# Two projections as one moving operand of 512 columns, and three turns in 64-row halves, in a two-layer graph network on one core

## The chip, the cores and the metric

The kernel runs on one core of one Trainium2 chip. The metric is device time in microseconds (us) of one execution.

## The reference

For each of 32 graphs `x` (256 tokens by 256 features) there are two layers, both added to their input. `adj` is one 256 by 256 matrix of zeros and ones for all graphs.

```
h  = relu(layernorm(x))
q, k, v = h @ Wq.T + bq, h @ Wk.T + bk, h @ Wv.T + bv          # 8 heads of 32
s  = where(adj == 0, -inf, q @ k.T / sqrt(32))                 # per head, 256 x 256
x  = x + (softmax(s) @ v) @ Wo.T + bo
h  = relu(layernorm(x))
mi, mj = h @ Wi.T, h @ Wj.T                                    # W = [Wi | Wj]
x  = x + deg * (mi + b) + adj @ mj                             # deg: row sums of adj
```

## The kernel before

All weights stay in SBUF. A graph's 256 tokens lie as TT = 2 blocks of 128 partitions, its 256 features as FC = 2 blocks. The dense products are taken in three passes: each fp32 operand is split into a high part, written by ScalarE as fp32r (functions ending in `_hi`), and the rest, which VectorE forms (`_lo`); `by_feature` and `by_token` then multiply high by high, high by low and low by high, 12 matmuls of 256 moving columns for a product of 256 by 256 by 256. Softmax runs per head: VectorE adds the mask and takes row minima of the negated scores (`row_minima`, L381), ScalarE makes the exponentials and their sums (`exps`, L290), TensorE turns the probabilities two heads at a time (`turn_probs` u = 0 to 3, L645), ScalarE copies them out of PSUM (`copy_probs`, L299), TensorE weighs V with them (`weigh`, L657). The reciprocal row sums are widened to 32 columns a head (`denominators`), turned (`turn_denominators`, L666), copied (`copy_denominators`, L329) and multiplied in (`normalise`).

There are three ways of using the TensorE array: whole matmuls of 128 rows; 64-row halves, in `turn_probs` alone, whose two halves run side by side into two PSUM banks (16 instructions of 64 moving columns for two heads); and 32-row or 32-column quarters, in `scores` (L624) and `weigh`. `turn`, which turns the normalised input (`turn_input`, L576), the middle rows (`turn_hidden`, L576 too), and `turn_denominators` use whole 128 by 128 transposes, four each. The second layer's two products are `neighbours` (Wj, 12 matmuls into bank 1) and `own` (Wi, 12 into bank 4); `aggregate` (L702) is `adj @ mj`, `project_out` (L569) the product with Wo.

Graphs are pipelined in software. Each engine has its own program, whose `step` lists its tasks in an order written out by hand; `at(-k)` means the graph that entered k steps ago. `pipeline` runs the steps for the first 8 graphs as straight code, then a loop with two steps a turn, then the rest as straight code; AHEAD = 3 steps lie before the first graph and BEHIND = 4 after the last. TensorE's order in a step is: `turn_probs` 2, `project_v`, `scores` of the first four heads, `turn_denominators`, `turn_probs` 3, `turn_input`, `turn_hidden`, `weigh` 0, `scores` of the other four, `weigh` 1, `project_q`, `neighbours`, `own`, `project_out`, `project_k`, `aggregate`, `turn_probs` 0 and 1. Every task waits on semaphores of other engines: for its operands, and in `bank_read` for the readers of what its PSUM bank held before. GpSimd normalises (`norm_1`, `norm_2`, after `rsqrt_1`, `rsqrt_2`) and makes three additions or subtractions; SyncE issues all DMAs: the input twice (`load_x` for the layer norm, `load_residual`) and the store. The tiles of a graph are double-buffered, but for SM, PR, PT and RS.

Of the kernel before, what the change touches and what calls it, by code (L numbers as in the profile page):

```python
# [5 lines left out]
F32 = mybir.dt.float32  # L6
# [11 lines left out]
def graph_layers(nc, x, qk_weights, other_weights, biases, bias_rows, adjacency, ident, out):  # L18
# [13 lines left out]
    with ExitStack() as ctx:  # L32
# [13 lines left out]
        weights = [sb(f"w_{n}", [P, 2, FC, D], F32R) for n in ("q", "k", "v", "o", "i", "j")]  # L46
        wq, wk, wv, wo, wi, wj = weights
# [16 lines left out]
        def two(name, shape, dt=F32):  # L64
# [7 lines left out]
        HT = two("HT", [P, 2, FC, N], F32R)  # L72
# [4 lines left out]
        SM = sb("SM", [P, H, TT, N])  # L77
        PR = sb("PR", [P, H, TT, N])
# [5 lines left out]
        PT = sb("PT", [P, H // 2, 2, 2 * N])  # L84
# [10 lines left out]
        MIB = two("MIB", [P, TT, D])  # L95
        OUT = two("OUT", [P, TT, D])
# [10 lines left out]
        q_mm, k_mm, v_mm, s_mm, t_mm, o_mm, y_mm, gt_mm, mi_mm = (  # L107
            sem(n) for n in ("q_mm", "k_mm", "v_mm", "s_mm", "t_mm", "o_mm", "y_mm", "gt_mm", "mi_mm"))
        mj_mm, a_mm, ht_mm, r_mm, hthi_ok, qhi_ok, khi_ok, exp_ok, pt_ok = (
            sem(n) for n in ("mj_mm", "a_mm", "ht_mm", "r_mm", "hthi_ok", "qhi_ok", "khi_ok", "exp_ok", "pt_ok"))  # L110
        othi_ok, gthi_ok, mjhi_ok, r_ok, st1_ok, ht_ok, qlo_ok, klo_ok, v_ok = (
            sem(n) for n in ("othi_ok", "gthi_ok", "mjhi_ok", "r_ok", "st1_ok", "ht_ok", "qlo_ok", "klo_ok", "v_ok"))
        min_ok, rd_ok, of_ok, x1_ok, st2_ok, gt_ok, mj_ok, mib_ok, out_ok = (
            sem(n) for n in ("min_ok", "rd_ok", "of_ok", "x1_ok", "st2_ok", "gt_ok", "mj_ok", "mib_ok", "out_ok"))
        dve_bn1, dve_bn2, dve_rd, dve_passed, pool_passed, rs1_ok, xn1_ok, xb_ok, ot_ok = (
            sem(n) for n in ("dve_bn1", "dve_bn2", "dve_rd", "dve_passed", "pool_passed", "rs1_ok", "xn1_ok", "xb_ok", "ot_ok"))
        rs2_ok, xn2_ok, x1b_ok, pe_passed, dve_mv1, dve_mv2 = (
            sem(n) for n in ("rs2_ok", "xn2_ok", "x1b_ok", "pe_passed", "dve_mv1", "dve_mv2"))
# [7 lines left out]
        AHEAD, BEHIND = 3, 4  # L126
# [9 lines left out]
        def pipeline(eng, step):  # L136
# [6 lines left out]
            first = 8  # L143
# [23 lines left out]
        def _(sp):  # L167
# [23 lines left out]
            def store(n, half, p):  # L191
                sp.wait_ge(out_ok, n + 1)
                sp.dma_start(out_t[n], OUT[p][:]).then_inc(stored[p], N_DMA)
# [12 lines left out]
        def _(pool):  # L206
# [29 lines left out]
            def rsqrt_2(n, half, p):  # L236
                pool.wait_ge(st2_ok, n + 1)
                pool.tensor_tensor(rs2[p][:], ve2[p][:], minus_half[:], ALU.pow).then_inc(rs2_ok, 1)  # L238
# [19 lines left out]
            def step(at):  # L258
                run(rsqrt_2, at(-4))
                run(norm_2, at(-4))  # L260
                run(rsqrt_1, at(+0))
                run(add_out_bias, at(-3))
                run(norm_1, at(+0))
                run(attended_lo, at(-3))
                run(add_deg_bias, at(-3))
# [5 lines left out]
        def _(act):  # L271
# [11 lines left out]
            def exps(n, half, p, h):  # L283
                act.wait_ge(min_ok, H * n + h + 1)

                wait(act, t_mm, H // 2 * (n - 1) + h // 2 + 1)
                if h == 0:
                    wait(act, rd_ok, n - 1)
                for t in range(TT):
                    last = act.activation(PR[:, h, t], SM[:, h, t], ACT.Exp, scale=-1.0,  # L290
                                          bias=MN[p][:, h, t:t + 1], accum_out=DEN[p][:, h, t:t + 1])
                last.then_inc(exp_ok, 1)

            def copy_probs(n, half, p, u):
                if u % 2 == 0:

                    wait(act, o_mm, FC * (n - 1) + u // 2 + 1)
                act.wait_ge(t_mm, H // 2 * n + u + 1)
                act.activation(PT[:, u], T_ps[u].rearrange("p g h n -> p g (h n)"), ACT.Copy).then_inc(pt_ok, 1)  # L299

            def input_hi(n, half, p):
# [3 lines left out]
                act.activation(HT[p][:, 0], HT_ps, ACT.Relu).then_inc(hthi_ok, 1)  # L305
# [19 lines left out]
            def copy_denominators(n, half, p):  # L325
# [3 lines left out]
                act.activation(RS[:], R_ps, ACT.Copy).then_inc(r_ok, 1)  # L329
# [7 lines left out]
            def hidden_hi(n, half, p):  # L337
                act.wait_ge(gt_mm, n + 1)

                wait(act, mi_mm, n - 1)  # L340
                act.activation(GT[p][:, 0], GT_ps, ACT.Relu).then_inc(gthi_ok, 1)

            def neighbours_hi(n, half, p):
                act.wait_ge(mj_mm, n + 1)
# [4 lines left out]
            def step(at):  # L349
                run(exps, at(-3), 5)  # L350
                run(exps, at(-3), 6)
                run(exps, at(-3), 7)
                run(k_hi, at(-2))
                run(copy_probs, at(-3), 0)
                run(copy_probs, at(-3), 1)
                run(copy_probs, at(-3), 2)
                run(copy_denominators, at(-3))
                run(copy_probs, at(-3), 3)
# [402 lines left out]
```

## Time and profile before

| | |
|---|---|
| median of 3 runs | 604.53 us (603.29 to 607.27) |
| the profiled execution's own time | 603.58 us |
| its span, first to last instruction | 601.3 us |
| granted TensorE clock, mean | 0.985 of full speed |
| busy: TensorE / ScalarE / VectorE / GpSimd | 576.8 / 510.2 / 498.0 / 327.6 us |

PE is TensorE's matmuls, PEld its weight loads, DVE VectorE, ACT ScalarE, POOL GpSimd, SP SyncE. Matmuls are pipelined and their ends are modelled, so that an engine shown as busy need not be at its peak. The span leaves out 2.3 us of the execution's own time.

### The profile page before, as it was taken

The numbers are of one execution on the slowest core, as the hardware profiler recorded it, in microseconds if no ns is written. First come the engines' busy times: TensorE is split into PE (matmuls) and PEld (weight loads), VectorE is DVE, ScalarE is ACT, GpSimd is POOL, SyncE is SP. The second block draws the span as 40 slices with busy tenths as digits, with TensorE's granted clock in tenths as the row PEclk, the third lists the DMA queues.
The fourth block names the chain that finished last, engine by engine and source line by source line (L and its number), as shares of the span: only waits on it lengthen the run. The fifth ranks groups of instructions, "written<-read, shape, count | busy, mean of one in ns | idle before, by whom it ended". The sixth has DMA issues, their size and how long they took to land.

```text
span 601.3 us, 22133 instructions
## 1 busy us (share of the span) xinstructions
PE 576.8 (96%) x7600; PEld 504.6 (84%) x7600; DVE 498.0 (83%) x1871; ACT 510.2 (85%) x1447; POOL 327.6 (54%) x293
## 2 busy tenths in 40 slices
PE   7679999999999999999999999999999999999965
PEld 7658899888888988888998888898888889988854
DVE  5868888988888898888889888888988888888841
ACT  2789888998888899888889988889998888899840
POOL 5226655556656555665655566665556656553451
PEclk9889999999999999999999999999999999999996
DMA  7110111111111101111110111111011111100110
GB/s 232 45 38 19 40 53 55 34 40 56 52 39 48 52 29 40 52 52 39 49 52 26 43 52 52 36 51 52 23 47 52 54 42 50 38 18 21 38 37 35
DMA packets 28685, 28.33 MB, mean 47 GB/s; under 512 B 1760, under 2 KB 28512, under 8 KB 28640
## 3 DMA queue, kind: packets, MB, share of 16 engines
q1 hardware_dynamic: 28640, 27.73, 14.7%
q8 instruction: 28, 0.46, 0.3%
q14 instruction: 17, 0.14, 0.1%
HBM read 19.34 MB, written 8.39 MB: 46 GB/s over the span
## 4 chain that ended last, share of the span: by engine, by line
PE 92%; DVE 3%; issue 1%; ACT 1%; DMA 1%; POOL 0%; POOLq 0%; SPq 0%; DVEq 0%
PE banks L569 31%; PE banks L562 16%; PE banks L645 12%; PE banks L657 11%; PE banks L624 10%; PE banks L576 5%; PE banks L702 5%; PE banks L666 3%; DMA bias_cols<-in_biases 1%; ACT PR L290 1%; DVE bn L398 0%; DVE K L392 0%; DVE SM L381 0%; DVE X L494 0%; POOLq L32 0%
## 5 line engine op out<-in xcount | busy, mean ns | idle before, releaser
L290 ACT ACTIVATE PR<-SM,MN 128x256 f32<-128x256 f32 x512 | 253.1, 505 | 0.0
L381 DVE CUSTOM_DVE_ANT_0 SM<-banks,mask 128x256 f32<-128x256 f32 x512 | 185.5, 419 | 16.1 <-PE banks L624 15.8
L299 ACT ACTIVATE PT<-banks 128x1024 f32<-128x1024 f32 x128 | 124.2, 1026 | 13.7 <-PE banks L645 12.3
L256 POOL TENSOR_TENSOR X1B<-X,deg_bias 128x512 f32<-128x512 f32 x32 | 41.3, 1289 | 127.4 <-DVE X L494 127.4
L290 ACT ACTIVATION_READ_ACCUMULATOR PR<-SM,MN 128x1 f32 x512 | 100.9, 197 | 0.0
L233 POOL TENSOR_TENSOR OT<-OF,OT 128x512 fp32r<-128x512 f32 x32 | 41.3, 1290 | 101.7 <-ACT OT L335 101.7
L246 POOL TENSOR_SCALAR XN<-X,mv,rs 128x256 f32<-128x256 f32 x64 | 82.1, 1287 | 8.1 <-POOL rs L238 8.1
L645 PE MATMUL banks<-idn,PR 64*128 64x64 f32 x2048 | 79.7, 226 | 0.2
L645 PEld LDWEIGHTS banks<-idn,PR 64*128 64x128 f32 x2048 | 70.0, 139 | 11.1 <-issue 6.0
L220 POOL TENSOR_SCALAR XN<-X,mv,rs 128x256 f32<-128x256 f32 x64 | 77.8, 1224 | 0.7 <-POOL rs L212 0.7
L624 PEld LDWEIGHTS banks<-K,Q 32*128 32x128 f32 x1536 | 50.6, 186 | 22.2 <-issue 15.6
L657 PE MATMUL banks<-PT,V 128*32 128x256 f32 x1024 | 68.3, 385 | 0.0
L624 PE MATMUL banks<-K,Q 32*128 32x256 f32 x1536 | 63.6, 296 | 4.9 <-issue 3.0
L562 PEld LDWEIGHTS banks<-HT,w_q 128*128 128x128 f32 x384 | 47.2, 192 | 14.9 <-issue 14.8
L569 PE MATMUL banks<-w_v,HT 128*128 128x256 f32 x384 | 53.4, 287 | 2.6 <-DVE w_v L443 2.6
L562 PE MATMUL banks<-HT,w_q 128*128 128x256 f32 x384 | 53.5, 290 | 2.2 <-DVE HT L387 2.2
L329 ACT ACTIVATE RS<-banks 128x512 f32<-128x512 f32 x32 | 19.1, 598 | 40.9 <-PE banks L666 40.9
L569 PE MATMUL banks<-w_j,GT 128*128 128x256 f32 x384 | 52.2, 286 | 1.5 <-DVE GT L387 1.4
L569 PE MATMUL banks<-w_i,GT 128*128 128x256 f32 x384 | 51.9, 285 | 0.0
L569 PE MATMUL banks<-w_o,OT 128*128 128x256 f32 x384 | 50.5, 281 | 1.4 <-issue 1.4
L398 DVE BATCH_NORM_STATS2 bn<-X 128x6 f32<-128x256 f32 x128 | 48.0, 417 | 4.6 <-DMA X<-in_x 3.5
L569 PEld LDWEIGHTS banks<-w_v,HT 128*128 128x128 f32 x384 | 46.9, 188 | 4.9 <-DVE w_v L443 2.8
(64 smaller groups left out, 1013.1 us busy)
## 6 DMA issues: line engine op xcount, KB each, us to landing
X<-in_x SPq DMA_DIRECT2D x32, 256.0 KB, 2.6
XB<-in_x SPq DMA_DIRECT2D x32, 256.0 KB, 2.8
out<-OUT SPq DMA_DIRECT2D x32, 256.0 KB, 2.1
other_raw<-in_other_weights SPq DMA_DIRECT2D x1, 1024.0 KB, 7.6
qk_raw<-in_qk_weights SPq DMA_DIRECT2D x1, 512.0 KB, 3.9
adj_both<-in_adjacency SPq DMA_DIRECT2D x1, 512.0 KB, 4.8
rows<-in_bias_rows SPq DMA_DIRECT2D x1, 384.0 KB, 8.0
idn<-in_ident SPq DMA_DIRECT2D x1, 64.0 KB, 3.9
```

What stands on the lines that cost most here:

```text
L220: last = pool.tensor_scalar(XN[p][:, t], X[p][:, t], mv1[p][:, t, 0:1], rs1[p][:, t:t + 1], ALU.subtract, ALU.mult)
L233: pool.tensor_tensor(OT[p][:, 1], OF[p][:], OT[p][:, 0].bitcast(F32), ALU.subtract).then_inc(ot_ok, 1)
L246: last = pool.tensor_scalar(XN2[p][:, t], X1[p][:, t], mv2[p][:, t, 0:1], rs2[p][:, t:t + 1], ALU.subtract, ALU.mult)
L290: last = act.activation(PR[:, h, t], SM[:, h, t], ACT.Exp, scale=-1.0, bias=MN[p][:, h, t:t + 1], accum_out=DEN[p][:, h, t:t + 1])
L299: act.activation(PT[:, u], T_ps[u].rearrange("p g h n -> p g (h n)"), ACT.Copy).then_inc(pt_ok, 1)
L381: last = dve.tensor_tensor_reduce(out=SM[:, h, t], in0=S_ps[h][:, t], in1=mask[:, t], scale=1.0, scalar=3e38, op0=ALU.add, op1=ALU.min, ac ...
L398: last = dve.bn_stats(bn[p][:, t], src[p][:, t])
L562: last = pe.matmul(dst[:, c], w[:, u, k, P * c:P * c + P], src[:, v, k], start=(n == 0), stop=(n == FC * len(PASSES) - 1))
L569: last = pe.matmul(dst[:, t], src[:, u, k, P * t:P * t + P], w[:, v, k], start=(n == 0), stop=(n == FC * len(PASSES) - 1))
L624: last = pe.matmul(S_ps[HC * c + a][:, t], Q[p][rows_a, u, c, P * t:P * t + P], K[p][rows_a, v, c], start=(i == 0), stop=(i == len(PASSES) ...
L645: last = pe.transpose(T_ps[u][:, g, h % 2, at_col:at_col + P // 2], PR[rows_g, h, t, P * k:P * k + P], idn[rows_g, rows_g])
L657: last = pe.matmul(O_ps[HD * a:HD * a + HD, c].rearrange("p (t g i) -> p t g i", t=TT, g=2), V[p][:, k, HD * h:HD * h + HD], PT[:, h // 2] ...
```

## The change

Wi and Wj are laid side by side in one tile, `w_ij`, and `own_and_neighbours` makes both products at once: 12 matmuls with 512 moving columns, into two banks. `turn_input`, `turn_hidden` and `turn_denominators` use `turn_halves`: eight transposes of 64 rows instead of four of 128, in pairs that write two banks. Their readers then see tokens by halves (first the 64-row halves g = 0 of both blocks, then g = 1): HT is kept so, hence K's columns, V's rows and the mask's columns (the adjacency is permuted on the host), while Q, RS and GT are put back in order as they are written, in runs of 64. `hidden_lo` becomes two instructions of 256 columns. The exponentials are made in place in PR (SM is gone); PR and PT are double-buffered; MIB and OUT lie in the tile that held the raw weights. The addition of epsilon to the variance moves from VectorE (`ve`, L408) to GpSimd. The PSUM banks of nearly all tiles and the order of every engine are new; a graph's work is spread over one step more (AHEAD 4, BEHIND 5, the straight code 10 graphs long), `scores` and `exps` of one graph being parted between two steps.

```diff
-        weights = [sb(f"w_{n}", [P, 2, FC, D], F32R) for n in ("q", "k", "v", "o", "i", "j")]
+        weights = [sb(f"w_{n}", [P, 2, FC, D], F32R) for n in ("q", "k", "v", "o")]
+        w_ij = sb("w_ij", [P, 2, FC, 2, D], F32R)
+        wi, wj = (w_ij[:, :, :, i] for i in range(2))
...
-        SM = sb("SM", [P, H, TT, N])
-        PR = sb("PR", [P, H, TT, N])
+        PR = two("PR", [P, H, TT, N])
-        PT = sb("PT", [P, H // 2, 2, 2 * N])
+        PT = two("PT", [P, H // 2, 2, 2 * N])
...
-        S_ps = [banks[:, i] for i in (5, 0, 1, 4, 1, 2, 3, 0)]
-        T_ps = [banks[:, 4:6:1], banks[:, 0:2:1], banks[:, 6:8:1], banks[:, 2:4:1]]
-        HT_ps, Q_ps, K_ps, V_ps, R_ps, O_ps, Y_ps, GT_ps, MJ_ps, MI_ps, A_ps = (
-            banks[:, i] for i in (7, 7, 3, 2, 6, 6, 5, 5, 1, 4, 2))
+        S_ps = [banks[:, i] for i in (0, 1, 7, 6, 0, 1, 2, 3)]
+        T_ps = [banks[:, 2:4:1], banks[:, 0:2:1], banks[:, 6:8:1], banks[:, 0:2:1]]
+        Q_ps, K_ps, V_ps, O_ps, Y_ps, A_ps = (
+            banks[:, i] for i in (4, 6, 5, 4, 4, 5))
+        IJ_ps = banks[:, 2:4]
+        MI_ps, MJ_ps = (IJ_ps[:, :, i] for i in range(2))
...
+        HT_ps, R_ps, GT_ps = (halves(i) for i in (2, 0, 6))
```

SyncE's step:

```diff
             def step(at):
+                run(load_residual, at(+0))
                 run(store, at(-4))
-                run(load_residual, at(-2))
-                run(load_x, at(+3))
+                run(load_x, at(+4))
```

GpSimd's `rsqrt_1` (`rsqrt_2` likewise), and its step in the new order:

```diff
             def rsqrt_1(n, half, p):
                 pool.wait_ge(st1_ok, n + 1)
+                stand_alone(pool, pool_passed)
+                pool.tensor_scalar(ve1[p][:], mv1[p][:, :, 1], LN_EPS, None, ALU.add).then_inc(ve1_ok, 1)
+                pool.wait_ge(ve1_ok, n + 1)
                 pool.tensor_tensor(rs1[p][:], ve1[p][:], minus_half[:], ALU.pow).then_inc(rs1_ok, 1)
...
+                run(norm_1, at(-1))
                 run(rsqrt_1, at(+0))
+                run(rsqrt_2, at(-5))
+                run(norm_2, at(-5))
+                run(add_out_bias, at(-4))
+                run(add_deg_bias, at(-5))
+                run(attended_lo, at(-4))
```

ScalarE: one of the copies out of halves (`hidden_hi` likewise), and its step in the new order:

```diff
-                act.activation(RS[:], R_ps, ACT.Copy).then_inc(r_ok, 1)
+                act.activation(by_halves(RS[:]), runs(R_ps), ACT.Copy).then_inc(r_ok, 1)
...
+                run(exps, at(-3), 2)
+                run(q_hi, at(-2))
+                run(k_hi, at(-2))
+                run(exps, at(-3), 3)
+                run(input_hi, at(-1))
+                run(copy_probs, at(-4), 3)
+                run(hidden_hi, at(-5))
+                run(copy_denominators, at(-4))
+                run(copy_probs, at(-3), 0)
+                run(exps, at(-3), 4)
+                run(attended_hi, at(-4))
                 run(exps, at(-3), 5)
                 run(exps, at(-3), 6)
+                run(neighbours_hi, at(-5))
+                run(copy_probs, at(-3), 1)
                 run(exps, at(-3), 7)
                 run(exps, at(-2), 0)
+                run(copy_probs, at(-3), 2)
                 run(exps, at(-2), 1)
```

VectorE: `hidden_lo`, and its step in the new order:

```diff
-                relu_lo(GT[p], GT_ps, gt_ok)
+                hi, lo = by_halves(GT[p][:, 0]), by_halves(GT[p][:, 1])
+                for g in range(2):
+                    last = dve.scalar_tensor_tensor(out=lo[:, g], in0=runs(GT_ps)[:, g], scalar=0.0, in1=hi[:, g].bitcast(F32),
+                                                    op0=ALU.max, op1=ALU.subtract)
...
+                run(row_minima, at(-3), 4)
+                run(row_minima, at(-3), 5)
+                run(row_minima, at(-3), 6)
+                run(row_minima, at(-3), 7)
+                run(q_lo, at(-2))
+                run(k_lo, at(-2))
+                run(denominators, at(-4))
+                run(input_lo, at(-1))
+                run(statistics_1, at(+1))
+                run(hidden_lo, at(-5))
+                run(normalise, at(-4))
                 run(row_minima, at(-2), 0)
                 run(row_minima, at(-2), 1)
                 run(row_minima, at(-2), 2)
                 run(row_minima, at(-2), 3)
+                run(copy_v, at(-2))
+                run(neighbours_lo, at(-5))
+                run(add_own, at(-5))
+                run(add_input, at(-4))
+                run(statistics_2, at(-4))
+                run(add_aggregate, at(-5))
```

TensorE: the turn in halves, the joint product, one of the changed waits, and its step in the new order:

```diff
-            def turn(dst, src, mm):
+            def turn_halves(dst, src, mm):
                 for c in range(FC):
                     for t in range(TT):
-                        last = pe.transpose(dst[:, c, P * t:P * t + P], src[:, t, P * c:P * c + P], idn[:])
+                        for g in range(2):
+                            rows_g = slice(P // 2 * g, P // 2 * g + P // 2)
+                            last = pe.transpose(dst[:, g, P // 2 * (TT * c + t):P // 2 * (TT * c + t + 1)], src[rows_g, t, P * c:P * c + P], idn[rows_g, rows_g])
...
+            def own_and_neighbours(n, half, p):
...
+                by_token(IJ_ps.rearrange("p t m f -> p t (m f)"), plain(GT[p]), w_ij.rearrange("p v k m f -> p v k (m f)"), ij_mm)
...
             def scores(n, half, p, c):
...
                 if c == 0:
-                    bank_read(n, ((pt_ok, -1, 1, 4),), ((gt_ok, -3), (mib_ok, -3), (min_ok, -1, 0, 8), (min_ok, -1, 1, 8), (min_ok, -1, 2, 8), (min_ok, -1, 3, 8), (min_ok, -1, 4, 8), (min_ok, -1, 7, 8), (mj_ok, -3), (x1_ok, -2)))
+                    bank_read(n, ((r_ok, -2), (gt_ok, -3)), ((klo_ok, 0), (min_ok, -1, 0, 8), (min_ok, -1, 1, 8), (min_ok, -1, 2, 8), (min_ok, -1, 3, 8), (min_ok, -1, 4, 8), (min_ok, -1, 5, 8), (pt_ok, -2, 1, 4), (pt_ok, -2, 2, 4), (pt_ok, -2, 3, 4)))
...
+                run(scores, at(-3), 1)
+                run(project_q, at(-2))
+                run(project_k, at(-2))
+                run(project_v, at(-2))
+                run(turn_input, at(-1))
+                run(turn_probs, at(-4), 3)
+                run(weigh, at(-4), 0)
+                run(turn_hidden, at(-5))
+                run(turn_denominators, at(-4))
+                run(turn_probs, at(-3), 0)
+                run(weigh, at(-4), 1)
+                run(scores, at(-2), 0)
+                run(own_and_neighbours, at(-5))
+                run(turn_probs, at(-3), 1)
                 run(turn_probs, at(-3), 2)
+                run(project_out, at(-4))
+                run(aggregate, at(-5))
```

## Rows read from the trace of the kernel before

**Rows 1.** The page, part 1: busy time of each engine.

```profile
PE 576.8 (96%) x7600; PEld 504.6 (84%) x7600; DVE 498.0 (83%) x1871; ACT 510.2 (85%) x1447; POOL 327.6 (54%) x293
```

**Rows 2.** The page, part 4: the chain that ended last, by engine.

```profile
PE 92%; DVE 3%; issue 1%; ACT 1%; DMA 1%; POOL 0%; POOLq 0%; SPq 0%; DVEq 0%
```

**Rows 3.** Windows of one graph each; the last line sums and averages three such.

```profile
core 0: us, PE busy (x) PEld busy (x) DVE busy (x) ACT busy (x) POOL busy (x), PEclk, DMA share, GB/s
...
302.78:320.25 17.47, 17.47 (x237) 15.31 (x237) 15.32 (x59) 15.78 (x47) 10.21 (x9) 1.00 0.13 45
...
sum 52.72, PE 52.69 PEld 46.00 DVE 45.75 ACT 47.27 POOL 30.58; mean PE 17.56 PEld 15.33 DVE 15.25 ACT 15.76 POOL 10.19
```

**Rows 4.** Chain in order of time, one graph step: start us, us, what.

```profile
302.78 1.56 PE banks L562 x12
304.34 4.25 PE banks L569 x36
308.60 1.38 PE banks L562 x12
309.98 0.94 PE banks L702 x8
310.92 1.64 PE banks L645 x41
312.56 1.61 PE banks L569 x12
314.17 0.91 PE banks L624 x22
315.08 0.59 PE banks L666 x4
315.67 0.64 PE banks L645 x16
316.31 1.02 PE banks L576 x8
317.33 1.00 PE banks L657 x16
318.33 0.91 PE banks L624 x23
319.25 1.00 PE banks L657 x16
```

**Rows 5.** The page, part 5: two of ScalarE's copies out of PSUM.

```profile
L299 ACT ACTIVATE PT<-banks 128x1024 f32<-128x1024 f32 x128 | 124.2, 1026 | 13.7 <-PE banks L645 12.3
...
L329 ACT ACTIVATE RS<-banks 128x512 f32<-128x512 f32 x32 | 19.1, 598 | 40.9 <-PE banks L666 40.9
```

**Rows 6.** Timeline of VectorE: start us, us, what; a start to the next is its cost.

```profile
303.61 0.41 DVE L381 CUSTOM_DVE_ANT_0 SM<-banks,mask 128x256 f32<-128x256 f32 x1
...
303.95 0.42 DVE L381 CUSTOM_DVE_ANT_0 SM<-banks,mask 128x256 f32<-128x256 f32 x1
...
306.85 0.17 DVE L408 TENSOR_SCALAR ve<-mv 128x2 f32<-128x2 f32 x1
306.93 0.68 DVE L506 TENSOR_TENSOR MJ<-banks,MJ 128x512 fp32r<-128x512 f32 x1
307.53 0.86 DVE L392 SCALAR_TENSOR_TENSOR Q<-banks,bq_s,Q 128x256 fp32r<-128x256 f32 x2
308.31 0.86 DVE L512 SCALAR_TENSOR_TENSOR MIB<-banks,deg,X1B 128x256 f32<-128x256 f32 x2
```

**Rows 7.** Groups by line with shapes apart: GpSimd's power of two elements a partition.

```profile
L238 POOL TENSOR_TENSOR rs<-ve,minus_half 128x2 f32<-128x2 f32 x32 | 22.8, 712 | 3.4
```

**Rows 8.** The page, part 6: loads of x, KB each, us to landing.

```profile
X<-in_x SPq DMA_DIRECT2D x32, 256.0 KB, 2.6
```

**Rows 9.** Windows of the head and the tail, columns as in rows 3.

```profile
0.00:30.00 30.00, 22.03 (x207) 20.74 (x209) 21.73 (x76) 14.76 (x42) 12.03 (x16) 0.94 0.43 139
30.00:100.00 70.00, 65.66 (x870) 56.63 (x867) 57.61 (x223) 63.41 (x185) 35.07 (x32) 0.98 0.12 36
560.00:602.00 42.00, 29.23 (x324) 24.88 (x316) 20.23 (x65) 18.23 (x47) 14.05 (x12) 0.86 0.09 27
```

More of the change, by code:

```diff
@@ new lines, in graph_layers, with halves, lying, runs @@
+        T_ps = [banks[:, 2:4:1], banks[:, 0:2:1], banks[:, 6:8:1], banks[:, 0:2:1]]
[3 more added lines that the diff above has]
+        MI_ps, MJ_ps = (IJ_ps[:, :, i] for i in range(2))
+        def halves(b):
+            return banks[:, b:b + 2, 0]
+        def lying(halved):
+            return halved.rearrange("p g c t i -> p g (c t i)")
+        def runs(halved):
+            return halved.rearrange("p g (m i) -> p g m i", i=P // 2)
@@ L109, in graph_layers @@
[L109 to L118, printed above, removed]
+        q_mm, k_mm, v_mm, s_mm, t_mm, o_mm, y_mm, gt_mm, ij_mm = (
+            sem(n) for n in ("q_mm", "k_mm", "v_mm", "s_mm", "t_mm", "o_mm", "y_mm", "gt_mm", "ij_mm"))
@@ L405, in statistics @@
                     last = dve.bn_aggr(mv[p][:, t], bn[p][:, t])
-                last.then_inc(mv_sem, 1)
-                dve.wait_ge(mv_sem, n + 1)
-                dve.tensor_scalar(ve[p][:], mv[p][:, :, 1], LN_EPS, None, ALU.add).then_inc(ok, 1)
+                last.then_inc(ok, 1)
             def statistics_1(n, half, p, early=False):
@@ L529, in step @@
                 run(row_minima, at(-2), 2)
-                run(input_lo, at(-1))
                 run(row_minima, at(-2), 3)
-                run(hidden_lo, at(-4))
-                run(row_minima, at(-2), 4)
-                run(normalise, at(-3))
-                run(row_minima, at(-2), 5)
-                run(row_minima, at(-2), 6)
-                run(row_minima, at(-2), 7)
-                run(statistics_1, at(+1))
-                run(neighbours_lo, at(-4))
-                run(q_lo, at(-1))
-                run(add_own, at(-4))
-                run(add_input, at(-3))
-                run(statistics_2, at(-3))
-                run(add_aggregate, at(-4))
+                run(copy_v, at(-2))
[4 more added lines that the diff above has]
+                run(add_aggregate, at(-5))
             pipeline(dve, step)
@@ L706, in step @@
             def step(at):
-                run(turn_probs, at(-3), 2)
-                run(project_v, at(-2))
-                run(scores, at(-2), 0)
-                run(turn_denominators, at(-3))
-                run(turn_probs, at(-3), 3)
-                run(turn_input, at(-1))
-                run(turn_hidden, at(-4))
-                run(weigh, at(-3), 0)
-                run(scores, at(-2), 1)
-                run(weigh, at(-3), 1)
-                run(project_q, at(-1))
-                run(neighbours, at(-4))
-                run(own, at(-4))
-                run(project_out, at(-3))
-                run(project_k, at(-1))
-                run(aggregate, at(-4))
-                run(turn_probs, at(-2), 0)
-                run(turn_probs, at(-2), 1)
+                run(scores, at(-3), 1)
[12 more added lines that the diff above has]
+                run(turn_probs, at(-3), 1)
+                run(turn_probs, at(-3), 2)
+                run(project_out, at(-4))
+                run(aggregate, at(-5))
             pipeline(pe, step)
@@ L742, in by_partition, with halves_first @@
         return laid(np.asarray(b).reshape(D // P, P).T)
+    def halves_first(a):
+        return a.reshape(a.shape[0], -1, 2, P // 2).transpose(0, 2, 1, 3).reshape(a.shape)
     arrays = {
```

164 lines of the change are left out of this document (78 added, 86 removed).

## The prediction

> **What bounds the kernel now.** The busy line comes first: TensorE 576.8 of 601.3 us, the next two engines near 500 [rows 1]. Since a busy TensorE may be waiting inside its pipeline, the chain of waits comes next: 92% of the span runs along TensorE [rows 2]. Then one graph at a time [rows 3]: of 17.47 us TensorE is busy in all 17.47, at a granted clock of 1.00 (the 2.4 GHz level), ScalarE in 15.78, VectorE in 15.32, GpSimd in 10.21; the mean of three graphs is 17.56. So in the middle of the run only TensorE's own work counts, until it falls by 1.7 us a graph and ScalarE is the floor. Last, the chain in order of time gives the price list of a step [rows 4]; its 13 pieces sum to 17.45. Prices are differences of its pieces:
> - A product of 12 matmuls of 256 columns costs 1.38 behind its own kind (the second of L562), 118 ns each where 36 stand in a row (4.25), so 1.38 to 1.42. Behind another way of using the array it costs 1.56 or 1.61: a change of form costs 0.18.
> - Halves: the piece of 1.64 is three `turn_probs`, 48 instructions (41 have records), the piece of 0.64 one of 16. The 32 between them cost 1.00, 31 ns each; the change of form 0.14.
> - Whole transposes: eight cost 1.02, four 0.59, so 0.108 each; the change 0.16.
> - `scores` 0.91 and `weigh` 1.00 follow a change of form in both orders and are taken whole; `aggregate` is 0.94.
>
> **Part 1, the joint product.** 24 x 118 ns = 2.83 become 12 matmuls of 512 columns. No row shows one. It can't go below 213 ns (a column a cycle at 2.4 GHz; no row beats that: 256 columns take 115 to 118) and gains nothing at 2 x 118 = 236. I take 222: 213 and, once, the 8 to 11 ns that 256 columns show over their 107. That is 2.66, a gain of 0.17 a graph, between 0 and 0.27. The Trainium skill ("TensorE: Matmul & The Clock Gate", on why 56 ns and not 53.3) has 2.5 ns over the columns' time, thus 216 here; the rows show 8 to 11, and by 216 the gain would be 0.24.
>
> **Part 2, the turns in halves.** 12 whole transposes, 12 x 0.108 = 1.30, become 24 halves of the very shape that `turn_probs` has, 24 x 0.031 = 0.75: a gain of 0.55. Upper bound of the cost: the lone group's 0.64 / 16 = 40 ns, 0.96 and a gain of 0.34. I take 31, since the new groups adjoin others of their form. The readers then write RS and GT in runs of 64. Reading two banks is no dearer: 1024 columns of PT take 1026 ns, 512 of RS 598 [rows 5]. For the broken writes no row stands; between nothing and a doubling (0.6 on ScalarE each), and I take nothing. `hidden_lo` as two instructions of 256 costs 0.78 like `q_lo` in place of the 0.60 of 512 columns, and each `ve` gives back 0.08 [rows 6]: VectorE stays at 15.3.
>
> **Part 3, the order.** Changes of form are ten before and ten after, since `turn_input` now adjoins `turn_probs` 3, and `turn_hidden` and `turn_denominators` adjoin `turn_probs` 0, but `turn_probs` 0 is parted from 1 and 2 and the joint product from `project_out`. The new step: scores 0.91, q 1.56, k 1.38, v 1.42, input and probs 3 0.14 + 24 x 0.031 = 0.89, weigh 1.00, hidden, denominators and probs 0 0.14 + 32 x 0.031 = 1.14, weigh 1.00, scores 0.91, joint product 0.18 + 2.66 = 2.84, probs 1 and 2 1.14, out 1.60, aggregate 0.94. Sum 16.73 against 17.45: 0.72 less, and in 32 graphs 23.0 us.
>
> Whether TensorE stays fed I placed task by task over one such step. ScalarE has 16.73 - 15.78 = 0.95 to spare, and its waits on TensorE (on k, on the hidden turn, on the joint product) fit in that. The tightest place is VectorE. From `project_out`'s end it runs, in its queue's order, `add_input`, `statistics_2`, `add_aggregate`, the minima of four heads, `q_lo`, `k_lo`, `denominators`, `input_lo`, `statistics_1`, `hidden_lo`; only then may the first `scores` start (it waits on `gt_ok`, as GT lies in two of its banks), and behind it stand the joint product, probs 1 and 2 and `project_out`. VectorE's share of this ring is 15.3 less what isn't in it: four heads 8 x 0.34 = 2.7, three tiles of 512 columns 1.8, `add_own` 0.78 [rows 6], so 10.0. TensorE's is 0.91 + 2.84 + 1.14 + 1.60 = 6.5. The ring is 16.5 before any hand-over, and so as long as TensorE's step. Two loops of one length disturb each other: I add 0.08 a step, 2.3 us over some 29 full steps (0 to 0.3 a step).
>
> The other moves are covered. `norm_2` on GpSimd waits for `statistics_2` (0.9 into the step) and two small instructions, ends near 4.8 and is wanted at 7.1; the added one costs up to the 0.71 of its like [rows 7]. Without that cover it would be 0.7 a step. `attended_lo` and `norm_1` behind it have 1.5 us and more. SyncE's queue now has `load_residual` in front, which waits for x1 of two graphs before; `store` and `load_x` stand behind it and go late in the step. The load lands in 2.6 us [rows 8], and `statistics_1` wants it some 7 us into the next step. The doubled PR and PT take waits away; in the middle TensorE does not wait now, so they give nothing by themselves, but without them the ring could not be so short.
>
> **Part 4, the ends.** TensorE idles 8, 4 and 13 us in the head and tail windows [rows 9], 25 us with a depth of four stages, some 6 a stage. One more stage costs 0 to 6, or saves 2 where the new order fills a gap of the head. I take 2: in the last graph the copy and the rest of mj (0.6 each) no longer run beside `own`'s matmuls, and GpSimd's extra instructions lie bare.
>
> **Sum.** -23.0 + 2.3 + 2.0 = -18.7 from the profiled execution's 603.6 us (span 601.3 and 2.3 around it): 584.9. That execution lay 1 us under the median of the three runs, within their spread. I predict 585.
>
> **Rivals.**
> - The ring or ScalarE sets the pace (0.13). Each 0.1 us on it above TensorE's 16.73 is 3 us. Broken writes are in it once (`hidden_lo`), two-bank reads twice; with 0.2 to 0.5 more the step is 17.0 to 17.3 and the time 590 to 599. For it: no slack in the sum above. Against: PT's copy shows two banks free of charge [rows 5].
> - The change doesn't give what it says (0.09): halves at 54 ns, so that 24 cost the 1.30 of 12 whole ones, and 512 columns at 236 or less. Then nothing is left but parts 3 and 4: 602 to 608; with the halves at 40 ns and no gain of the joint product, 603.6 - 10.9 + 4.3 = 597. Against: 48 halves in 1.64 [rows 4]. The Trainium skill ("TensorEngine Tiling (Array Packing)", Instruction Overhead) speaks for this rival: some 60 cycles per matmul, so that one should not cut a dimension that is small already. The trace disagrees: 31 ns for 64 columns.
> - Slower (0.06): `project_q` now writes PSUM in runs of 64 columns. If that makes its 12 matmuls dearer, it eats the 18.7 us of the sum, from 18.7 / 32 / 12 = 49 ns each on: above 164 ns a matmul in place of 115 the kernel is slower. At double price (230 ns) the step is 16.73 + 1.38 = 18.1 and the time 603.6 + 0.66 x 32 + 4.3 = 629. Against: `weigh` writes such runs now, and its 16 matmuls, four side by side, take 0.88 without the change of form: 0.22 for 256 columns, twice the 0.108 that whole transposes of 128 columns take with unbroken output [rows 4]. The Trainium skill ("PSUM — Partial Sum Buffer", Specifications) says that any non-contiguous pattern slows matmuls significantly; by these rows it does not.
>
> **How the numbers follow.** The forecast has 0.72; its own range is 576 (joint product at 213, no stall, 2 saved at the ends) to 590. The range reaches into the first two rivals, to 597, and leaves out some 2 in 10. About 1% is what a measurement of this kernel can tell from no change: under 598.5 is faster. Faster: 0.72, most of the first rival (0.11) and a little of the second: 0.84. Same 0.10, slower 0.06.
>
> **What would show it.** The turns' pieces in the chain vanish into L645-like ones, 12 pairs at about 62 ns. The joint product has 12 matmuls 220 to 225 ns apart. A graph's window is 16.7 to 16.9 long with TensorE busy throughout. If the ring binds, TensorE waits in front of the first `scores` with `hidden_lo` last, and a graph is above 17. If `project_q` is slow, its piece is over 2 us. The forecast is wrong if ScalarE shows no idle time at all, or if the two ends hold more than 30 us of TensorE's idle time.

## The result, and the profile after

| | before | after |
|---|---|---|
| median | 605.43 us (603.29 to 607.27, 4 runs) | 629.75 us (625.71 to 631.64, 4 runs) |
| profiled execution, own time / span | 603.58 / 601.3 us | 629.89 / 628.1 us |
| granted TensorE clock, mean | 0.985 | 0.965 |

The change makes the kernel slower: ratio 1.0391, 95% interval 1.035 to 1.0432. The forecast was 585 us, faster.

The page after, parts 1 and 4 (busy time, and the chain that ended last, by engine):

```profile
PE 576.4 (92%) x7600; PEld 478.8 (76%) x7600; DVE 521.8 (83%) x1839; ACT 522.4 (83%) x1447; POOL 338.1 (54%) x357
...
PE 50%; DVE 32%; issue 14%; ACT 2%; DVEq 1%; POOL 1%; POOLq 0%; ACTq 0%
```

TensorE has as many busy microseconds as in [rows 1], which says little; the chain says more. It ran along TensorE for 92% of the span [rows 2] and does so for 50% now, with VectorE 32% and "issue" (time in which an engine waits for nothing that the profile shows) 14%. VectorE shows 24 us more busy time although it has fewer instructions.

The windows after, columns as in [rows 3]: one graph, then the head and the tail of [rows 9]:

```profile
318.59:336.43 17.84, 17.28 (x240) 14.33 (x236) 16.05 (x58) 16.13 (x46) 10.48 (x12) 1.00 0.15 44
...
0.00:30.00 30.00, 20.38 (x158) 19.07 (x159) 18.32 (x61) 10.45 (x25) 15.35 (x21) 0.80 0.45 147
30.00:100.00 70.00, 62.79 (x829) 53.54 (x828) 54.80 (x208) 60.17 (x173) 29.13 (x33) 0.89 0.09 28
560.00:629.00 69.00, 48.43 (x533) 37.69 (x531) 35.55 (x110) 35.47 (x94) 26.23 (x26) 0.87 0.10 32
```

A graph takes 17.84 in place of 17.47, and TensorE stands idle in 0.56 of it, at a granted clock of 1.00 in both. So TensorE no longer covers the whole step, and the ends got longer too. To part the two I cut each span at the rows of `scores`: the first scores of the fourth graph and of the last graph, 28 graphs apart. The end is what follows; the runs of the next section are in the same table.

| us | to the 4th graph's scores | 28 graphs (each) | last graph's scores to the end | span |
|---|---|---|---|---|
| before | 68.64 | 490.78 (17.53) | 41.9 | 601.3 |
| after | 71.70 | 499.81 (17.85) | 56.6 | 628.1 |
| e1, GpSimd's order | 67.96 | 473.09 (16.90) | 55.7 | 596.7 |
| e8, and the last steps' order | 70.11 | 473.09 (16.90) | 51.4 | 594.6 |
| e6, before, one step deeper | 67.94 | 490.87 (17.53) | 43.7 | 602.5 |

Of the 26.8 us by which the span grew, 3.1 lie in the head, 9.0 in the 28 graphs and 14.7 in the end. The head is the least certain: e1 and e8 run the same program there and differ by 2.2. The granted clock from 50 to 70 us was 1.00 in e1 and before, 0.83 in e8 and after.

Where a step loses its time is in the chain in order of time, after (start us, us, what; compare [rows 4]; the pieces too short for this view lie in the gaps). The lines are those of the changed kernel: L593 is a product such as `own_and_neighbours` (at 322.76) or `project_out`, L586 `project_q` and `project_k`, L608 a turn in halves, L684 `turn_probs`, L696 `weigh`, L663 `scores`, L733 `aggregate`, L492 and L497 `denominators`, L513 `add_input`.

```profile
317.54 0.17 DVE RD L492
317.98 0.10 issue
318.12 0.94 issue
319.06 0.29 DVE RDX L497
319.35 0.23 issue
319.58 0.47 PE banks L608 x8
320.05 0.71 PE banks L684 x16
320.75 1.00 PE banks L696 x16
321.79 0.97 PE banks L663 x21
322.76 2.99 PE banks L593 x12
325.75 1.14 PE banks L684 x32
326.89 1.60 PE banks L593 x12
328.52 0.70 DVE X L513
```

From `project_out` (326.89) the chain leaves TensorE for VectorE, as the ring of the prediction does, and comes back at 319.58 in `turn_denominators`, behind `RDX`. Ahead of that stand 0.94 of "issue", in which no engine is seen waiting. The timelines of three engines show what lies there (start us, us, what, idle before):

```profile
317.71 1.28 POOL L278 TENSOR_TENSOR X1B<-X,deg_bias 128x512 f32<-128x512 f32 x1
...
317.73 1.61 DVE L497 COPY RDX<-RD 128x256 f32<-128x256 f32 x2
...
319.58 0.47 PE L608 MATMUL banks<-idn,RDX 64*128 64x64 f32 x8 [0.52 <-DVE RDX L497]
```

The two copies of `denominators` take 1.61 together. The second begins at 319.06 in the chain, so the first held VectorE from 317.73 to 319.06, until 0.07 after the end of GpSimd's `add_deg_bias` (317.71 + 1.28 = 318.99). Before, the same two copies took 0.50; they began at 312.06, when GpSimd stood idle until 312.27, and `norm_2` came only then (the last line is a `norm_2` without copies beside it):

```profile
309.93 1.29 POOL L256 TENSOR_TENSOR X1B<-X,deg_bias 128x512 f32<-128x512 f32 x1 [4.20 <-DVE X L494]
311.32 0.71 POOL L238 TENSOR_TENSOR rs<-ve,minus_half 128x2 f32<-128x2 f32 x1
312.27 2.58 POOL L246 TENSOR_SCALAR XN<-X,mv,rs 128x256 f32<-128x256 f32 x2 [0.24 <-POOL rs L238]
...
312.06 0.50 DVE L478 COPY RDX<-RD 128x256 f32<-128x256 f32 x2
...
586.29 2.43 POOL L246 TENSOR_SCALAR XN<-X,mv,rs 128x256 f32<-128x256 f32 x2 [0.24 <-POOL rs L238]
```

So the two engines met before as well, the other way round: the copies were first and kept their length, and `norm_2` took 2.58 instead of 2.43. All 30 of its instructions that ran beside a copy are longer than the 34 that did not, 1.37 against 1.22 us at the median.

That makes a theory: **VectorE's copy from SBUF to SBUF stands still while GpSimd's addition runs, and the new order puts the two side by side in every graph.** 1.61 - 0.50 = 1.1 us more on a ring that had 16.5 without hand-overs (the time from one engine's end to the next one's start) give 17.6, and with hand-overs this can be the 17.85 measured. Rivals: the price list is wrong (the joint product, `project_q`'s broken runs, the halves), or the greater depth and a lower granted clock at the start cost the time.

### The profile page after: what moved, and what is told of

It reads as the page before. It is cut to its first block, busy times and chain, and to the rows that moved or that the text cites. A ratio compares the mean times of both kernels' runs of the same rounds, so it can differ in the third digit from the quotient of the medians.

```text
span 628.1 us, 21965 instructions
## 1 busy us (share of the span) xinstructions
PE 576.4 (92%) x7600; PEld 478.8 (76%) x7600; DVE 521.8 (83%) x1839; ACT 522.4 (83%) x1447; POOL 338.1 (54%) x357
## 4 chain that ended last, share of the span: by engine, by line
PE 50%; DVE 32%; issue 14%; ACT 2%; DVEq 1%; POOL 1%; POOLq 0%; ACTq 0%
PE banks L593 25%; DVE PR L402 11%; PE banks L684 10%; PE banks L663 5%; DVE K L413 4%; DVE bn L419 4%; PE banks L696 4%; DVE X L513 4%; DVE RDX L497 3%; PE banks L608 2%; PE banks L586 2%; DVE Q L413 2%; DVE MN L402 1%; ACT PT L320 1%; PE banks L577 1%
## 5 line engine op out<-in xcount | busy, mean ns | idle before, releaser
L311 ACT ACTIVATE PR<-PR,MN 128x256 f32<-128x256 f32 x512 | 253.2, 499 | 2.6 <-DVE MN L402 2.6
L402 DVE CUSTOM_DVE_ANT_0 PR<-banks,mask 128x256 f32<-128x256 f32 x512 | 181.4, 420 | 18.5 <-PE banks L663 17.9
L320 ACT ACTIVATE PT<-banks 128x1024 f32<-128x1024 f32 x128 | 130.4, 1019 | 9.4 <-PE banks L684 6.0
L593 PE MATMUL banks<-w_ij,GT 128*128 128x512 f32 x384 | 101.4, 414 | 1.7 <-DVE GT L523 1.5
L311 ACT ACTIVATION_READ_ACCUMULATOR PR<-PR,MN 128x1 f32 x512 | 97.8, 191 | 0.0
L684 PE MATMUL banks<-idn,PR 64*128 64x64 f32 x2048 | 84.9, 228 | 8.8 <-issue 7.7
L684 PEld LDWEIGHTS banks<-idn,PR 64*128 64x128 f32 x2048 | 73.8, 141 | 24.0 <-issue 21.7
L593 PEld LDWEIGHTS banks<-w_ij,GT 128*128 128x128 f32 x384 | 72.5, 195 | 21.6 <-DVE GT L523 2.2
L663 PEld LDWEIGHTS banks<-K,Q 32*128 32x128 f32 x1536 | 52.4, 190 | 22.8 <-issue 18.4
L663 PE MATMUL banks<-K,Q 32*128 32x256 f32 x1536 | 64.9, 300 | 4.8 <-DVE MN L402 2.5
L696 PE MATMUL banks<-PT,V 128*32 128x256 f32 x1024 | 68.7, 386 | 0.0
L258 POOL TENSOR_SCALAR ve<-mv 128x2 f32<-128x2 f32 x32 | 7.1, 223 | 94.4 <-DVE mv L426 94.4
L586 PE MATMUL banks<-HT,w_q 128*128 128x256 f32 x384 | 55.7, 297 | 1.5 <-DVE HT L408 1.5
L593 PE MATMUL banks<-w_o,OT 128*128 128x256 f32 x384 | 54.0, 291 | 0.0
L586 PEld LDWEIGHTS banks<-HT,w_q 128*128 128x128 f32 x384 | 49.2, 200 | 6.0 <-issue 2.1
L593 PE MATMUL banks<-w_v,HT 128*128 128x256 f32 x384 | 49.4, 278 | 2.4 <-DVE w_v L462 2.4
L586 PE MATMUL banks<-HT,w_k 128*128 128x256 f32 x384 | 50.5, 282 | 0.0
L593 PEld LDWEIGHTS banks<-w_o,OT 128*128 128x128 f32 x384 | 47.7, 192 | 2.3
```

The source lines that it names most:

```text
L311: last = act.activation(PR[p][:, h, t], PR[p][:, h, t], ACT.Exp, scale=-1.0, bias=MN[p][:, h, t:t + 1], accum_out=DEN[p][:, h, t:t + 1])
L320: act.activation(PT[p][:, u], T_ps[u].rearrange("p g h n -> p g (h n)"), ACT.Copy).then_inc(pt_ok, 1)
L402: last = dve.tensor_tensor_reduce(out=PR[p][:, h, t], in0=S_ps[h][:, t], in1=mask[:, t], scale=1.0, scalar=3e38, op0=ALU.add, op1=ALU.min, ...
L586: last = pe.matmul(dst[c], w[:, u, k, P * c:P * c + P], src[:, v, :, k].rearrange("p g t i -> p g (t i)"), start=(n == 0), stop=(n == FC * ...
L593: last = pe.matmul(dst[:, t], block(u, k, t), w[:, v, k], start=(n == 0), stop=(n == FC * len(PASSES) - 1))
L663: last = pe.matmul(S_ps[HC * c + a][:, t], Q[p][rows_a, u, c, P * t:P * t + P], K[p][rows_a, v, c], start=(i == 0), stop=(i == len(PASSES) ...
```

## The experiments

In each, "a graph" is the mean over the 28 graphs as in the table above. Ratios are to the kernel before, with 95% intervals.

**e1: one line of GpSimd's order.** The changed kernel with `attended_lo` ahead of `add_deg_bias`. As `attended_lo` waits for the normalised output, the addition moves past the copies.

```diff
                 run(add_out_bias, at(-4))
-                run(add_deg_bias, at(-5))
                 run(attended_lo, at(-4))
+                run(add_deg_bias, at(-5))
```

> The changed kernel with attended_lo ahead of add_deg_bias in GpSimd's order, nothing else. In its trace the first of the two RDX copies takes 1.41 us where the second and both of before take 0.28 to 0.29, and it ends 0.15 us after GpSimd's add_deg_bias, which ran beside it. Theory A (the copy stands still while GpSimd's addition runs): the copies take 0.5 together again, TensorE no longer waits before turn_denominators, a graph takes 16.8 to 17.0 us in place of 17.84, the run 600 to 606 us. Rival B (VectorE's ring is too long whatever the copy does): the wait only moves, a graph takes 17.4 or more, 618 to 630 us. Rival C (the copy is slow by its own data or semaphore): nothing changes, 630 us.

601.75 us (596.31 to 604.7, 10 runs), ratio 0.9934 (0.9895 to 0.9973): 28 us under the changed kernel, and 0.7% under the one before, which is less than the 1% that the prediction held to be distinguishable. The profiled execution took 598.51 us (span 596.7), so its span is 31.4 below the changed kernel's: 26.7 of that in the 28 graphs, 3.7 in the uncertain head, 0.9 in the end. The groups of the tile `RDX` (duration in ns: min/median/max), after and then e1:

```profile
L497 DVE COPY RDX<-RD x64: 278/397/1471, 49.0 to 596.6; 128x256 f32<-128x256 f32 x64
```

```profile
L497 DVE COPY RDX<-RD x64: 279/293/1347, 48.2 to 566.2; 128x256 f32<-128x256 f32 x64
```

Half of the copies were long, and the median now is a short one; a graph takes 16.90. A window of e1 over 100 us (columns as in [rows 3]) shows TensorE idle nowhere:

```profile
300.00:400.00 100.00, 100.00 (x1410) 83.85 (x1409) 89.27 (x338) 94.75 (x268) 62.02 (x67) 1.00 0.16 46
```

So 0.95 us a graph (17.85 - 16.90), and with it most of the loss, goes with the place of that one addition. With TensorE busy throughout, e1's chain is also the price list of the new step (the second `weigh` follows at 320.33 and takes 1.00 like the first):

```profile
304.42 0.91 PE banks L663 x21
305.34 2.97 PE banks L593 x12
308.31 1.14 PE banks L684 x32
309.45 1.57 PE banks L593 x12
311.02 0.94 PE banks L733 x8
311.96 0.91 PE banks L663 x21
312.88 2.92 PE banks L586 x24
315.80 1.36 PE banks L593 x12
317.16 0.39 PE banks L608 x8
317.55 0.50 PE banks L684 x16
318.05 1.00 PE banks L696 x16
319.05 0.74 PE banks L608 x16
319.79 0.54 PE banks L684 x16
```

**e2: the same order, another instruction in place of the copy.** Is it any VectorE instruction beside GpSimd's addition, or this kind? The changed kernel, `add_deg_bias` left where it collides, writes the same `RDX` by a reduction over one element (one SBUF input), and in a second kernel by a maximum of RD with itself (two SBUF inputs).

```diff
-                    last = dve.tensor_copy(RDX[p][:, t], RD[p][:, :, t:t + 1].to_broadcast([P, H, HD]))
+                    wide = RD[p][:, :, t:t + 1].to_broadcast([P, H, HD])
+                    last = dve.tensor_reduce(RDX[p][:, t], wide.rearrange("p h (d o) -> p h d o", o=1), AX_X, ALU.max)
```

```diff
-                    last = dve.tensor_copy(RDX[p][:, t], RD[p][:, :, t:t + 1].to_broadcast([P, H, HD]))
+                    wide = RD[p][:, :, t:t + 1].to_broadcast([P, H, HD])
+                    last = dve.tensor_tensor(RDX[p][:, t], wide, wide, ALU.max)
```

> The changed kernel with GpSimd's order as it is; RDX is written by a reduction over one element (256 results, one input) in place of the copy. Theory A, if what collides is this kind of copy: the two take 0.6 to 0.7 together with GpSimd's addition beside them, a graph takes 16.9 to 17.1 us, the run 602 to 608. If any VectorE instruction on SBUF collides with GpSimd, 1.4 us as before and 630. Rival B: 618 to 630. Rival C by its data: as slow as the copy, 630.

> As the reduction, but RDX is the larger of RD and RD: an elementwise instruction with two inputs, both in SBUF. If only the copy collides, the two take 0.6 to 0.7 together and the run 602 to 608 us; if every instruction that reads two streams from SBUF does, the first takes about 1.4 and the run is about 630. The Trainium skill (SBUF, on the shared port pair) expects the second.

The reduction: 606.52 us (603.63 to 607.64, 10 runs), ratio 1.0001 (0.9971 to 1.0032), 17.04 a graph. Two inputs: 636.44 us (one run), 18.11 a graph. Timelines of VectorE and GpSimd in the one and in the other:

```profile
323.59 1.29 POOL L278 TENSOR_TENSOR X1B<-X,deg_bias 128x512 f32<-128x512 f32 x1
...
323.78 0.75 DVE L498 TENSOR_REDUCE RDX<-RD 128x256 f32<-128x256 f32 x2
```

```profile
320.48 1.28 POOL L278 TENSOR_TENSOR X1B<-X,deg_bias 128x512 f32<-128x512 f32 x1
...
320.51 1.88 DVE L498 TENSOR_TENSOR RDX<-RD 128x256 f32<-128x256 f32 x2
```

The reductions run beside GpSimd's addition and take their 0.41 each; the two-input instruction, 0.41 when GpSimd is not in the way, takes 1.54 here (the pair's 1.88 less the 0.34 by which a second one lengthens a pair, 0.75 - 0.41) and ends some 0.3 after the addition. So it is neither GpSimd's work as such nor the place in the order alone: with the order as it was, the loss goes or stays with the kind of the VectorE instruction. The reduction is 0.13 longer than a short copy, twice a graph, and a graph of 17.04 is 0.14 longer than e1's.

**e3: the joint product undone.** The changed kernel with 24 matmuls of 256 columns into the same banks in place of 12 of 512.

```diff
-                by_token(IJ_ps.rearrange("p t m f -> p t (m f)"), plain(GT[p]), w_ij.rearrange("p v k m f -> p v k (m f)"), ij_mm)
+                for t in range(TT):
+                    for m in range(2):
+                        for i, (k, u, v) in enumerate((k, u, v) for k in range(FC) for u, v in PASSES):
+                            last = pe.matmul(IJ_ps[:, t, m], GT[p][:, u, k, P * t:P * t + P], w_ij[:, v, k, m],
+                                             start=(i == 0), stop=(i == FC * len(PASSES) - 1))
```

> The changed kernel with the joint product as 24 matmuls of 256 columns into the same two banks. The wide matmuls follow each other at 231 ns, two narrow ones at 2 x 116. Theory A: the product lies on the ring, but its length hardly changes: 630 us within 3. If the wide operand gives the 0.17 us a graph that was forecast, 635; if it costs something, 625.

631.47 us (630.6 to 632.35, 4 runs), ratio 1.0422 (1.0373 to 1.0472), 17.91 a graph against 17.85. The piece of its chain:

```profile
324.93 3.04 PE banks L727 x24
```

3.04 against 2.99 after: the wide operand is worth 0.05 a graph, not 0.17.

**e9: one of the turns undone, in e1.** `turn_denominators` as four whole transposes again, with a plain copy behind it.

```diff
-                turn_halves(R_ps, RDX[p].rearrange("p t h d -> p t (h d)"), r_mm)
+                for c in range(FC):
+                    for t in range(TT):
+                        last = pe.transpose(R_ps[:, c, P * t:P * t + P], RDX[p][:, t, HC * c:HC * c + HC], idn[:])
```

> Swapped GpSimd order, with turn_denominators as four whole transposes into one bank again, in its new place between turn_hidden and turn_probs 0. By the price list: 4 x 0.109 and two more changes of form, 0.15 and 0.14, in place of 0.25: 0.48 more a graph, 17.4 us in place of 16.9, the run 614 to 618. If the halves saved only columns and the changes of form cost nothing, 17.1 and 608; if TensorE has slack there, 602.

612.99 us (612.01 to 614.42, 4 runs), ratio 1.0132 (1.0103 to 1.0161), 17.24 a graph against e1's 16.90, with TensorE busy in all of 300 to 400 us. The halves of this one turn are worth 0.34 a graph, the changes of form that they save among them.

**e5: epsilon on VectorE again, in e1.** Two `ve` of 0.08 a graph go back into VectorE's queue.

```diff
-                pool.tensor_scalar(ve1[p][:], mv1[p][:, :, 1], LN_EPS, None, ALU.add).then_inc(ve1_ok, 1)
...
+                dve.tensor_scalar(ve[p][:], mv[p][:, :, 1], LN_EPS, None, ALU.add).then_inc(ok, 1)
```

> The kernel with the swapped GpSimd order, and the epsilon added on VectorE again. In the changed kernel the first norm_1 begins 0.4 us later than before and takes 3.92 in place of 2.58 us, beside VectorE's work on the weights. Theory: the first turn comes 1 to 2 us sooner, TensorE doesn't stand still in front of it, each of the two bare norm_2 in the tail begins 0.2 us sooner: 598 to 600. VectorE's ring grows by two small instructions: if that binds, a graph goes from 16.9 to 17.1 and the run to 604 to 607.

612.85 us (608.56 to 614.26, 5 runs), ratio 1.0114 (1.0069 to 1.0159), 17.25 a graph: TensorE's busy share from 300 to 400 us falls from 100.00 to 98.43, and its chain has `hidden_lo` and "issue" ahead of the first scores. That is more than was expected in either case, and the 0.08 is why: it leaves out the wait in front of `ve` for the statistics. From the start of the two `BATCH_NORM_AGGREGATE`, which end the statistics, to the next instruction that is not a `ve`, e5 needs 0.46 and 0.36 at the median (`statistics_2`, `statistics_1`), e1 0.23 and 0.17. So two `ve` put 0.4 into VectorE's queue, and 0.35 of it reaches the graph: VectorE's ring is as long as TensorE's step.

**e4 and e7: a longer warm-up.** The granted clock from 30 to 100 us is 0.95 in e1 and 0.98 before [rows 9]. e4 is e1 with 40 warm-up matmuls in place of 24 (`WARM_UP = 40`), e7 has e5's edit as well.

> The kernel with the swapped GpSimd order, and 40 idle matmuls in place of 24 at the start. There TensorE stands still for 2.15 us in front of the first turn, its granted clock falls to the 1.2 GHz level, and the first project_q and project_k take 2.9 and 2.8 us in place of 1.6. Theory D (the head's loss is largely the clock): the first aggregate, at 74.5 us, comes 3 to 6 us sooner and the run takes 596 to 599. Rival E (the head's loss is the added stage's waits): the first two products are faster by 2.6 us together, but the step after them waits for the same ScalarE and VectorE work, and the run stays at 600 to 603.

> Swapped GpSimd order, 40 idle matmuls and epsilon on VectorE together. If the gains of the two are of the same waits, as fast as the better of them; if they add, 593 to 597.

e4: 604.4 us (597.73 to 605.39, 10 runs), ratio 0.9959 (0.9917 to 1.0); e7: 613.47 (607.97 to 615.3, 4 runs), ratio 1.0104 (1.0033 to 1.0175). The warm-up ended at 12.5 us and held up the first turn (10.18 in e1). The first `project_q` and `project_k` took 1.65 and 1.58 in place of e1's 2.45 and 2.34, but the clock from 30 to 100 us was 0.88, not higher: the longer warm-up gains nothing, and neither run came out as expected. It doesn't show what the clock is worth. Among e4's ten executions the time goes with the mean granted clock: 597.7 to 597.8 us at 0.983 (three), 603.6 to 605.4 at 0.961 to 0.966 (seven).

**e6: the depth by itself.** The kernel before with the second layer one step later (BEHIND 5, the waits on banks moved by one graph), its own order kept.

```diff
-        AHEAD, BEHIND = 3, 4
+        AHEAD, BEHIND = 3, 5
...
-                run(turn_hidden, at(-4))
+                run(turn_hidden, at(-5))
```

> The kernel before with its second layer one step later (turn_hidden to aggregate and their readers at -5 in place of -4, BEHIND 5), nothing else. Theory E (a stage more costs by itself): a graph stays at 17.5 us, the first aggregate comes some 8 to 14 us later, the run is 6 to 10 us longer, 611 to 615. Rival D (the ends lose by the clock and by the new order, not by depth): 604 to 607.

604.62 us (603.53 to 605.41, 10 runs), ratio 0.9984 (0.9961 to 1.0006). The end is 43.7 long in place of 41.9. One step more does not by itself cost 13 us at the end. This step lies between the two layers, though, and the change's between `scores` and `exps`.

**e8: another order for the last steps, in e1.** In the last two steps, where only two graphs are left, each engine serves the last graph ahead of the one before it; TensorE's list:

```diff
+            def last(at):
+                run(turn_probs, at(-4), 3)
+                run(weigh, at(-4), 0)
+                run(turn_denominators, at(-4))
+                run(weigh, at(-4), 1)
+                run(turn_hidden, at(-5))
+                run(project_out, at(-4))
+                run(own_and_neighbours, at(-5))
+                run(aggregate, at(-5))
```

> Swapped GpSimd order, and in the last two steps alone every engine takes the last graph's attention before the hidden rows of the graph ahead of it (TensorE: turn_probs 3, weigh 0, turn_denominators, weigh 1, turn_hidden, project_out, own_and_neighbours, aggregate). In the trace of the swapped order the last turn_denominators stands 3.5 us behind turn_hidden, which waits for norm_2 of the graph ahead. Theory F (the drain loses because each queue keeps the order of the full steps): the last norm_2 begins some 5 us sooner, the time from the last scores of heads 0 to 3 to the end falls from 55.6 to about 50 us, the run is 5 us shorter, 595 to 598. Rival (the chain of the last graph is as long in any order): no change, 600 to 603.

596.46 us (594.22 to 598.77, 4 runs), ratio 0.9849 (0.9805 to 0.9893): the fastest here, faster than both kernels. The end shrinks from 55.7 to 51.4. What is left of it shows in the timelines of TensorE and ScalarE, the last graph's two halves of `scores` and the end of its last exponentials, before and in e1:

```profile
559.42 0.98 PE L624 MATMUL banks<-K,Q 32*128 32x256 f32 x24
...
563.15 0.98 PE L624 MATMUL banks<-K,Q 32*128 32x256 f32 x24
...
571.86 0.19 ACT L290 ACTIVATION_READ_ACCUMULATOR PR<-SM,MN 128x1 f32 x1
```

```profile
541.05 0.98 PE L663 MATMUL banks<-K,Q 32*128 32x256 f32 x24
...
548.59 0.98 PE L663 MATMUL banks<-K,Q 32*128 32x256 f32 x24
...
555.17 0.60 ACT L362 ACTIVATE GT<-banks 128x512 fp32r<-128x512 f32 x1 [1.47 <-PE banks L608]
...
563.04 0.19 ACT L311 ACTIVATION_READ_ACCUMULATOR PR<-PR,MN 128x1 f32 x1
```

From the first scores to the last exponential it is 572.05 - 559.42 = 12.6 before and 563.23 - 541.05 = 22.2 in e1, 9.6 more; from there to the end 29.3 before and 33.5 in e1, 4.2 more. In e8 it is 29.2 again, which is all that e8 takes off the end. So the larger part lies ahead of the last exponential: the second half of the scores comes 7.5 us after the first instead of 3.7, and on ScalarE the exponentials stand behind `hidden_hi` of another graph, which waits 1.47 for TensorE. That this parting of `scores` and `exps` over two steps costs the whole 9.6 is read from these rows and was not tried.

## Why the prediction was wrong

By the profiled executions the miss is 629.9 - 584.9 = 45.0 us. The table splits it: what e1 takes back 31.4, the ends 11.1 (13.1 more than before in e1, against 2.0), the steps 3.0 (17.7 gained in e1's 28 graphs, against 23.0 - 2.3), and 0.5 back outside the span (1.8 around it in place of 2.3). Of the 31.4, the 26.7 in the 28 graphs are the collision; the 3.7 of the head may in part be the clock, and by the medians e1 takes back 28.0. The 3.0 of the steps is mostly counting, since the forecast took 32 graphs: over 28 it makes 28 x (0.72 - 0.08) = 17.9.

**The step that failed is "The other moves are covered."** It asked of the moved GpSimd instructions who waits for each, and `add_deg_bias` was not even among those that it named, since nobody waits for it soon. It did not ask what VectorE does at that moment. A copy on the ring that I held to be as long as TensorE's step got 1.1 us longer, VectorE's share of the ring some 11.1 in place of 10.0, and the ring then decided (e1, e2). The rival "the ring or ScalarE sets the pace" was right about which loop would bind and about its price for each 0.1 us, but it looked for 0.2 to 0.5 us in broken writes and two-bank reads; those are free: the copies of RS and GT take 0.60 in e1 as before. TensorE did wait, and a graph was above 17, but the wait stood in front of `turn_denominators` behind `RDX`, not in front of the first `scores` behind `hidden_lo`. And the chance of slower was put on another mechanism: that its 629 us is nearly the time measured is a coincidence.

The Trainium skill ("SBUF — State Buffer", section "SBUF: two separate sides") has the rule that the prediction should have weighed: VectorE, in its two-port fast mode or with two SBUF inputs, and GpSimd lock a shared pair of ports for a whole instruction; whichever starts first gets it, and the other does not slow down but stops. The runs agree in each case: the copy (0.02 behind GpSimd's addition in the graph shown) stretched from 0.28 to as much as 1.47 us, the two-input instruction from 0.41 to as much as 1.61, and the one-input reduction stayed at 0.41 to 0.42; before, where the copies were first, they kept their length and `norm_2` took 0.15 longer. That the copy is in the fast mode no row says; that it takes 0.13 less than the reduction of the same tile speaks for it.

**Part 1 was too large.** The joint product takes 2.97 in e1's chain where 2.84 was forecast; less the change of form of 0.18, by 12, that is 232 ns a matmul, not 222. It is twice the 115 to 118 of 256 columns, the end of the range with next to no gain; e3 measures 0.05 a graph.

**Part 2 was nearly right.** `turn_input` and `turn_probs` 3 take the 0.89 that was forecast (0.39 + 0.50 in e1's chain). `turn_hidden`, `turn_denominators` and `turn_probs` 0 take 0.74 + 0.54 = 1.28 in place of 1.14. For one turn of the three e9 shows a gain of 0.34, changes of form and all.

**Part 3 was right as a price list.** The pieces of e1's step sum to 16.89 where 16.73 was forecast: 0.13 more in the joint product, 0.14 more in the halves just named, 0.11 less in the others. That two loops of one length leave no slack is e5's result too: some 0.4 more on VectorE is 0.35 a graph. The price of `ve` in part 2, 0.08, was too low by the wait in front of it. The stall of 0.08 a step that part 3 added did not come: with the collision gone, a graph is as long as its pieces, and this made up for part of what parts 1 and 2 had priced too low.

**Part 4 was too small.** 2 (0 to 6) was argued from idle time per stage of depth. Its sign of being wrong, more than 30 us of TensorE's idle time at the two ends, came: 37.4 in the three windows after. e6 says that a step more between the layers is harmless, e4 that a longer warm-up does not help; e8 finds 4.3 in the order of the last steps, and 9.6 lie in the late exponentials of the last graph, place shown, cause open. The head, 0.7 shorter in e1 and 1.5 longer in e8, decides nothing. How much of the ends is the clock stays open too: its mean was 0.965 after and 0.985 before.

**The other rivals.** "Doesn't give what it says" was right for the 512 columns and wrong for the halves. "Slower by `project_q`" fell: `project_q` and `project_k` together take 2.92 in e1, with runs of 64 in the one, against 1.56 + 1.38 before [rows 4]. The Trainium skill's line on non-contiguous patterns in PSUM ("PSUM — Partial Sum Buffer", Specifications), weighed there, has no support here either.

## What to carry to other kernels

When an instruction of GpSimd is moved, look not only at who waits for it but at what VectorE does beside it: a copy from SBUF to SBUF or an instruction with two SBUF inputs there can stand still until GpSimd's has ended. Where a loop over several engines is as long as the bound engine's step, every instruction on it has to be priced in its new company, and a row of 0.94 "issue" with no engine waiting is a place to lay the timelines side by side. Spend separate thought on the drain of a software pipeline, the steps in which the last graphs leave it: a step that is tight in the middle says nothing of how long the last graph takes to leave it.

## What the runs showed of the hardware that I had not expected

- Beside a GpSimd addition of two 128x512 fp32 tiles (1.28 us), a 128x256 fp32 copy from SBUF to SBUF on VectorE took as much as 1.47 us instead of 0.28, and a two-input maximum as much as 1.61 instead of 0.41, while GpSimd's own 1.28 stayed at the median; a reduction over one element, which writes the same tile, took 0.41 to 0.42 beside it. VectorE's row minima, which read PSUM and one SBUF tile, ran beside GpSimd's additions in e1 at their usual 0.42.
- Where the copies had started first, it was GpSimd that took longer: `norm_2` before, 1.37 an instruction beside a copy in place of 1.22.
- An fp32r matmul of 512 moving columns takes 232 ns, twice one of 256 (115 to 118): the wider operand saves next to nothing per instruction.
- `project_q` writes PSUM in runs of 64 columns at the price of unbroken writes.
